# Linear attention in another order within a round, and three loops written out

**Profile.** The page is one execution under the profiler, slowest core; times in us unless marked ns, Lnnn a source line. Parts: engine busy times, 40 slices in busy tenths (PEclk is TensorE's granted clock), DMA queues, the critical chain, the costliest instruction groups (busy, mean ns, idle before and its releaser), DMA issues. The chain is left out here.

```text
span 1671.9 us, 41153 instructions
## 1 busy us (share of the span) xinstructions
PE 1250.0 (75%) x14170; PEld 1015.6 (61%) x14170; DVE 1023.1 (61%) x2496; ACT 804.4 (48%) x2268; POOL 550.7 (33%) x712
## 2 busy tenths in 40 slices
PE   4998996865999067660662999996089189999878
PEld 3786775545999067550551788875079156666656
DVE  5786774532555657641346688875045579999833
ACT  2554442323666056510341555541056079999943
POOL 3222220673445025416451333320734132232200
PEclk8999996887999578855785899996589679999989
DMA  6109600111221320001214000000121310000001
GB/s 206 30 24 155 107 4 1 40 51 56 65 63 54 102 95 20 1 0 44 75 59 170 27 13 12 14 3 1 51 61 57 110 32 11 10 11 10 2 13 38
DMA packets 100757, 79.47 MB, mean 48 GB/s; under 512 B 11504, under 2 KB 94448, under 8 KB 99696
## 3 DMA queue, kind: packets, MB, share of 16 engines
q1 hardware_dynamic: 91632, 58.86, 13.7%
q0 software_dynamic: 8960, 18.43, 3.3%
HBM read 46.71 MB, written 30.55 MB: 46 GB/s over the span
## 5 line engine op out<-in xcount | busy, mean ns | idle before, releaser
L270 ACT ACTIVATE big<-bankS 128x1024 f32<-128x1024 f32 x128 | 131.1, 1024 | 189.5 <-PE bankS L337 189.5
L1363 POOL DMA_INDIRECT outputs<-big,places x152 | 148.0, 974 | 179.7 <-DVE big L1396 173.6
L1413 ACT ACTIVATE key_on<-bankS,b 128x128 f32<-128x128 f32 x528 | 153.3, 369 | 101.4 <-PE bankS L1431 100.1
L1376 DVE COPY big<-w_big 128x512 f32 (+1 forms) x152 | 60.2, 396 | 206.5 <-PEq L1288 85.2
L186 DVE TENSOR_REDUCE xnT<-bankS 128x8 f32<-128x1024 f32 x128 | 156.4, 1222 | 35.3 <-PE bankS L330 35.2
L1431 PE MATMUL bankS<-key_on,big 128*128 128x128 f32 x1056 | 152.6, 286 | 14.8 <-issue 5.8
L330 PE MATMUL bankS<-kz,two 32*128 32x256 f32 x1024 | 154.5, 421 | 9.2 <-ACT two L299 4.9
L551 ACT ACTIVATE big<-big,top 128x128 f32<-128x128 f32 x512 | 152.9, 392 | 2.6 <-DVE top L474 2.6
L337 PE MATMUL bankS<-two 32*128 32x256 f32 x1024 | 148.6, 407 | 4.1 <-issue 3.0
L1431 PEld LDWEIGHTS bankS<-key_on,big 128*128 128x128 f32 x1056 | 134.8, 198 | 26.3 <-issue 19.1
L1280 POOL DMA_INDIRECT rows_in<-key_neg,slots x128 | 124.3, 971 | 70.3 <-issue 37.8
(11 more groups left out here) (294 smaller groups left out, 3138.4 us busy)
## 6 DMA issues: line engine op xcount, KB each, us to landing
big<-rows_in SPq DMA_DIRECT2D x38, 258.0 KB, 2.7
big<-outputs SPq DMA_DIRECT2D x16, 512.0 KB, 4.1
rows_in<-key_neg SPq DMA_DIRECT2D x5, 1548.0 KB, 15.8
ctxT<-in_ctxT SPq DMA_DIRECT2D x96, 64.0 KB, 1.8
w_big<-in_w SPq DMA_DIRECT2D x2, 2304.0 KB, 10.9
w_big<-in_w SPq DMA_DIRECT2D x2, 2048.0 KB, 10.2
outputs<-big,places POOLq DMA_INDIRECT x152
rows_in<-key_neg SPq DMA_DIRECT2D x2, 1032.0 KB, 20.2
```

The costliest lines, as they stand in the source:

```text
L270: nc.scalar.activation(B.probsT[n % 2][:, pair * 1024:(pair + 1) * 1024], ST[:], ACT.Exp).then_inc(expd, 1)
L1363: nc.gpsimd.indirect_dma_start(core.outputs, bass.IndirectOffsetOnAxis(ap=core.places[:, t:t + 1], axis=0), X.y[:, t % 8 * D:(t % 8 + 1) * ...
L1413: last = nc.scalar.activation(X.hT[t.in8 % 4][:, k * P:(k + 1) * P], S[t.slot][:, k * P:(k + 1) * P], w.act, bias=w.b1[:, bass.ds(e * C + ...
```

**Old kernel.**

| | us |
|---|---|
| time, median of 3 runs | 1679.98 |
| lowest and highest run | 1673.68 and 1679.98 |
| the profiled execution's own time | 1673.69 |
| its span | 1671.9 |
| PE busy in the span | 1250.0 (75%) |
| DVE busy | 1023.1 (61%) |
| ACT busy | 804.4 (48%) |
| POOL busy | 550.7 (33%) |

**Computes.**

```python
# layer 1, attention (16 heads of depth 8)
qh = split_heads(layernorm(q @ wq)); kh = split_heads(layernorm(k @ wk)); vh = split_heads(layernorm(v @ wv))
q_prime = relu(qh) + EPS_K
k_prime = (relu(kh) + EPS_K) * em
kv = einsum('bhnd,bhne->bhde', k_prime, vh * em)
z = 1.0 / (einsum('bhnd,bhd->bhn', q_prime, k_prime.sum(axis=-2)) + EPS_K)
att = einsum('bhnd,bhde,bhn->bhne', q_prime, kv, z).reshape(bsz, -1, D_MODEL)
return layernorm(att @ dense_w + dense_b)
# experts, for the token's expert e
y = act(x @ w1[e] + b1[e]) @ w2[e] + b2[e]
# dense part (layer 3 and the shared expert of layer 0)
y = gelu(x @ w1 + b1) @ w2 + b2
# the body of a layer
x = x + tanh(g_xattn[l]) * attention(layernorm(x), ctx_1024)
x = x + tanh(g_ffn[l]) * ffn(layernorm(x))
```

**Modification.** Within a round of the linear attention, VectorE's `mix_kv` (the masking of the K-V products for the attention) goes from the round after to the end of its own round, and `rectify_k` goes ahead of `add_x`; ScalarE takes the root for the output norm ahead of `keep_attT`; TensorE computes `outer` right after `turn_q`, ahead of the next round's projections. The loops of `expert_tiles` (all engines), `feed_forward` and `combine` are written out, and a tile's expert stays in its register until two tiles later.

```diff
@@ -812,19 +812,19 @@
                     stats(t)
                 if here(t - 3):
                     invert_y(t - 3)
-                if here(t - 1):
-                    mix_kv(t - 1)
                 if here(t):
                     invert(t)
                     scale_k(t)
                 if here(t - 1):
                     divide(t - 1)
+                if here(t):
+                    rectify_k(t)
                 if here(t - 3):
                     add_x(t - 3)
                 if here(t - 2):
                     stats_y(t - 2)
                 if here(t):
-                    rectify_k(t)
+                    mix_kv(t)
             dve.wait_ge(stats_new, ROUNDS)
 
         @block.gpsimd
@@ -960,10 +960,11 @@
             for t in STEPS:
                 if here(t):
                     square_q(t)
+                if here(t - 3):
+                    roots_y(t - 3)
                 if here(t - 2):
                     keep_attT(t - 2)
                 if here(t - 3):
-                    roots_y(t - 3)
                     scale_y(t - 3)
                 if here(t):
                     roots(t)
@@ -1045,13 +1046,12 @@
                     finish(t - 2)
                 if here(t):
                     turn_q(t)
+                    outer(t)
                 if here(t + 1):
                     turn_x(t + 1)
                     project(t + 1)
                 if here(t - 1):
                     scramble(t - 1)
-                if here(t):
-                    outer(t)
 
 
 def norm_and_route(nc, sem, core, w):
@@ -1313,15 +1313,9 @@
     def staged(eng, step):
 
         known = {}
-        for c in range(-2, 8):
+        for c in range(-2, tiles + 2):
             step(Tile(0, c), known)
-        with eng.Fori(0, (tiles - 16) // 8) as i:
-            known = {}
-            for u in range(8):
-                step(Tile(i, 8 + u), known)
-        known = {}
-        for c in range(tiles - 8, tiles + 2):
-            step(Tile(0, c), known)
+            known.pop(c - 2, None)
 
     def real(t):
         return not isinstance(t.n, int) or 0 <= t.n < tiles
@@ -1348,11 +1342,8 @@
                 sp.dma_start(X.rows[:, t.four * 4 * RW:(t.four + 1) * 4 * RW].rearrange("p (j d) -> p j d", d=RW),
                              rows(rows_in, t)).then_inc(rows_landed[t.four], 16)
 
-            for c in (0, 4, 8, 12):
+            for c in range(0, tiles, 4):
                 load(Tile(0, c))
-            with sp.Fori(0, (tiles - 16) // 8) as i:
-                load(Tile(i, 16))
-                load(Tile(i, 20))
 
         @block.gpsimd
         def _(pool):
@@ -1461,7 +1452,7 @@
 
         @block.vector
         def _(dve):
-            with dve.Fori(0, loads // 2) as i:
+            for i in range(loads // 2):
                 for u in range(2):
                     c, batches = u % copies, [(i * (2 // copies) + u // copies) * EIGHT + j for j in range(EIGHT)]
                     dve.wait_ge(landed[u], i * 16 + 16)
@@ -1524,7 +1515,7 @@
             for s in (hidden_out, y_read, y_ready):
                 sp.sem_inc(s, CREDIT)
             if out is not None:
-                with sp.Fori(0, NBLK) as i:
+                for i in range(NBLK):
                     sp.wait_ge(added, i * X + X)
                     sp.dma_start(out[bass.ds(i * BLOCK, BLOCK)].rearrange("n p d -> p n d"),
                                  tile_of(core.x, i, BLOCK * D).rearrange("p (n d) -> p n d", d=D)).then_inc(stored, 16)
@@ -1532,7 +1523,7 @@
 
         @block.tensor
         def _(pe):
-            with pe.Fori(0, NBLK // 2) as i:
+            for i in range(NBLK // 2):
                 for j in range(2 * X + 1):
                     e, half = j % X, j // X
                     for c in range(C):
@@ -1558,7 +1549,7 @@
 
         @block.scalar
         def _(act):
-            with act.Fori(0, NBLK // 2) as i:
+            for i in range(NBLK // 2):
                 for j in steps():
                     e = j % X
 
@@ -1573,7 +1564,7 @@
         def _(dve):
             if rest is not None:
                 rest(dve)
-            with dve.Fori(0, NBLK // 2) as i:
+            for i in range(NBLK // 2):
                 for j in steps():
                     e, half = j % X, j // X
                     dve.wait_ge(y_ready, i * (2 * X) + j + 1 + CREDIT)
```

**Forecast.** It took TensorE to bound the expert stages except at loop edges, and engine round trips the linear attention; 13 + 2 + 3 = 18 us off runs of 1673.7 to 1680.0 gave 1659 us, 1647 to 1672 in 8 of 10.

**After the run.** New time over old: 0.9858, so faster.

| | before | after |
|---|---|---|
| time, median (us) | 1678.87 | 1653.04 |
| lowest and highest run | 1673.68 and 1679.98 | 1651.61 and 1658.70 |
| the profiled execution's own time | 1673.69 | 1658.7 |
| its span | 1671.9 | 1656.9 |

The ratio is 0.9858, 95% interval 0.9827 to 0.989: 1.4% faster, 25.8 us by the medians of four runs each. The two profiles are only 15.0 us apart, so they were cut into stages, each from the start of its norm (first VectorE instruction of line 86) to the next one's. By this cut the linear attention lasts from 582.0 to 723.5 us before.

A forecast was written before the change was run, and what follows sets the result against it.

The forecast's parts named there:

- The edge was priced at 1.2 us from layer 0 and counted 13 times: Expert tile loops: an iteration of 8 tiles took 16.33 us against 15.12; written out, 13 iterations give 15.6 us at most.
- the term for layer 1: Expert tiles of layer 1: smaller tiles may be held by the scatters themselves, so 13 us counted of 15.6 at most.
- the expert stages are bound by TensorE: Expert stages: TensorE sets a steady pace, 1.89 us a tile inside an iteration, except at the edges of the engine loop.
- The branch, the refilled pipeline and the expert registers: Expert tile loops: the three things an iteration pays 1.2 us for, the registers being read again; written out, this goes away.
- The dense part of layer 3 gains nothing: Dense part of layer 3: no gain, since its chain goes straight from one iteration's last matmuls into the next's first.
- 2 us for the additions and shorter ends: Additions of expert outputs, which wait for DMA, and the shorter ends: 2 us off together.
- The linear attention, 0.3 us a round, 3 in all: Linear attention rounds: attention matmuls and root start earlier, GpSimd's wait stays; 0.3 us a round, some 3 us in 8 rounds.
- The strongest way to the other side: Linear attention and written-out programs: serial mix_kv costs 16 us, instruction stalls cancel the edges' gain; 1690 us; slower: 0.07.
- The sum: Whole kernel: 13 + 2 + 3 = 18 us off, from runs between 1673.7 and 1680.0.

**Why the prediction was right in its direction and range, and where its terms missed.**

**The main cause** is the loop edges of the expert tiles, and in them VectorE's program alone. With only the tiles written out the three expert stages, from first to last scatter, fell from 278.4 to 257.6 us in sum (256.9 with the whole change); with VectorE's loop put back into the changed kernel they were at 279.4, and with TensorE's and ScalarE's loops put back instead at 257.4. Over all ten profiles the sum lies at 276.5 to 280.6 us in the four kernels with VectorE's loop, and at 256.8 to 257.6 in the four without it and without repeated reads. VectorE copies each tile's expert weights, and TensorE waits for these copies. At an edge VectorE reads three experts again ahead of its copies: at each of the 13 starts of an iteration, and at the three exits from the loops. TensorE reads no expert at all, and ScalarE reads one per tile in either kernel (152). The trace counts VectorE's register loads in line 1333 before and 1327 after (ns: shortest, median, longest):

```profile
L1333 DVEq TENSOR_LOAD <-tile_expert x200: 298/310/559, 391.4 to 1295.7; - x100
```

```profile
L1327 DVEq TENSOR_LOAD <-tile_expert x152: 298/420/557, 401.7 to 1281.9; - x152
```

48 more loads of 0.31 us, each with 0.19 us of register arithmetic. The written-out kernel with these reads repeated at every eighth tile got back 9.6 us. The other 12.9 of the 22.5 us come with what else VectorE's program does in its loop. One part is the branch. Its record is short (56 ns at the median, 13 times), but what follows comes late: at the ten edges where it goes back, VectorE's next register instruction starts 0.21 to 0.27 us behind the branch's end, and the first register load 0.47 to 0.55 us after the start of the instruction that counts the loop; at the three exits these are 0.03 and 0.16 us. Ten times 0.5 us ahead of the reads makes some 5 us, an estimate from these rows. For the rest there is the arithmetic on the loop's register, and a granted clock of 0.97 in layer 1; two kernels meant to separate the arithmetic did not, so its share stays open.

**The edge was priced at 1.2 us from layer 0 and counted 13 times, 13 us after a cut for layer 1; the tile stages lost 20.8 to 21.5 us.** For layers 0 and 2 the price held: 7.9 + 3.2 = 11.1 us over 10 iterations. The step that failed is the term for layer 1: it was cut to about 1 us (13 less ten times 1.2), "since layer 1's smaller tiles may be held by the scatters themselves", and that stage lost 10.4 us in 3 iterations, the largest share. Its 39 pitches from scatter to scatter averaged 60.98 / 39 = 1.56 us before and 1.30 after, and GpSimd's scatters leave every 1.27 us at best (0.97 busy, 0.30 until the next). So it became bound by the scatters from end to end through the change; before, they ran at that pace only in stretches between the edges. That the expert stages are bound by TensorE holds for layers 0 and 2 (busy 132.35 of 133.61 and 71.45 of 72.71 us after), not for layer 1 (44.65 of 50.61). With half as many matmuls in its tiles as in layer 2 (336 against 637 for 40 tiles) VectorE has less slack to make up a late edge; that is a reading of the trace and was not tested by itself.

About 2 us of the 10.4 are the clock's. Before, TensorE fell to the lower of its two levels in this stage, twice for 3.4 us after several waits in a row, and the granted clock was 0.94; after, it was 1.00. With the new order of the linear attention alone, so with the tile loops in place, the clock stayed at 1.00 too, and the stage lasted 58.99 us instead of 60.98. That leaves 8.4 us, 2.8 for an iteration.

**"The branch, the refilled pipeline and the expert registers":** of these three the registers were right, some half of the cost, and the branch of VectorE counts beside them; TensorE's and ScalarE's branches and refills cost 0.5 us, though TensorE's record of a branch lasted 0.21 us where it went back and 0.08 at an exit. The Trainium skill, in "Runtime: NRT & Kernel Launch", section "Instruction fetch mechanics", says that a taken branch to a target outside the fetched window makes the engine stall on a fetch. No such fetch stands behind the gaps after these branches: between 440 and 530 us, in which VectorE, ScalarE and TensorE each branch back five times in the kernel before, the queues that bring instructions moved one packet (8 KB, at 490.0 us).

**The dense part of layer 3 gains nothing:** right. It went from 78.5 to 78.3 us; written out alone with the additions the kernel took 1.0012 of the time.

**2 us for the additions and shorter ends:** missed. The additions wait for DMA, as the prediction itself said (14.7 us in four waits of VectorE after layer 0's tiles); from last scatter to the next stage they lasted 39.1, 31.8 and 32.7 us before and 39.5, 31.7 and 32.0 after.

**The linear attention, 0.3 us a round, 3 in all:** the mechanism was right, the size off; the rounds got 0.67 us shorter and the stage 5.6, and 5.5 with the new order alone. VectorE's waits in four rounds, before:

```profile
DVE lin L746 <- ACT lin L935: 8.0, 4, 2.0
DVE x L791 <- POOL key_on L869: 4.5, 4, 1.2
DVE lin L774 <- PE bankS L1020: 2.2, 4, 0.6
```

and after (columns: us in total, times, longest; one wait for GpSimd more falls into the stretch):

```profile
DVE lin L739 <- ACT lin L930: 6.2, 4, 1.6
DVE x L791 <- POOL key_on L869: 5.8, 5, 1.2
```

The wait for a root only moved, to the second root, and became 0.44 us shorter, as foreseen; what was not counted is the wait of line 774 for the attention matmuls, 2.2 us in four rounds. It ended because mix_kv, and with it these matmuls, now come ahead of the next round's stats and no longer behind them. rectify_k, 0.27 us longer after the change, takes a part back. The granted clock in these rounds rose from 0.88 to 0.97; how much of the gain is the clock's was not separated.

**The strongest way to the other side,** mix_kv serial at the end and 16 us more, did not come: mix_kv left the round's middle as it entered its end, and the written-out tiles of layer 0 kept the 1.89 us that a tile took inside an iteration before.

**The sum** was 18 us, measured 25.8; the time, 1653.04 us, lies in the range of 1647 to 1672, 6 us below the 1659 that were forecast. The terms erred the same way for the tiles and the linear attention, and the 2 us of the additions, which did not come, partly made up for it by luck.

**What to carry to other kernels.**

Price a loop's edge in each stage that has one, since the same edge can cost most where the tile is shortest: 1.1 us in the long tiles here, 2.8 in the short ones without the clock's share. The edges of other engines may cost nothing, as those of TensorE and ScalarE here. Look for the engine whose program feeds the others and reads registers from memory at the edge; putting the loop back for one engine at a time finds it. Where an untouched stage varies by 12 us from profile to profile, compare stages, not totals.

**What the runs showed of the hardware that was not expected.**

The first attention, the same in all kernels, lasted 243.6 to 255.7 us. Between 60 and 250 us its DMA queue moved 12.35 MB in some 26,000 packets; their time took 39.4% of the 16 DMA engines' span there in the shorter profile (before) and 44.5% in the longer (after). While they ran, TensorE stood still several times without another engine that held it up (<- issue). Its waits from 140 to 225 us, before:

```profile
PE bankA L355 <- issue: 3.9, 1, 3.9
PE bankS L337 <- issue: 3.0, 2, 1.7
PE bankO L380 <- issue: 0.7, 1, 0.7
```

and after, with one more stop of 3.3 us:

```profile
PE bankO L380 <- issue: 4.8, 2, 3.3
PE bankA L355 <- issue: 3.9, 1, 3.9
PE bankS L337 <- issue: 3.0, 2, 1.5
```

No run tried why the engine stands still there, but the traces point at its instructions. In all ten profiles TensorE had 43 stops of over 1 us between 140 and 225 us, and each ended 2.4 to 3.5 us after a packet of 16 KB had started on a queue that brings instructions (q8). In the kernel before these packets started at 142.8, 154.6 and 165.3 us, and TensorE went on at 145.4, 157.2 and 168.4; eight more of them in this time brought no such stop.

VectorE's rectify_k (line 806) took 0.41 us before and 0.68 after, without a change of its own: after the change it starts while GpSimd's product of line 867 is under way (649.98 to 651.25 us) and ends 0.29 us behind it, alike in five of the eight rounds.

```profile
650.86 0.68 DVE L806 TENSOR_SCALAR big<-big 128x512 f32<-128x512 f32 x1
```

The Trainium skill, in "SBUF — State Buffer", section "Who interferes with whom", says that a tensor_scalar in a two-port mode shares a port pair with GpSimd, and that whoever comes second waits for the whole instruction of the other. The 0.68 us agree with it; the 0.41 us before do not, since there the instruction (640.09 us) lay wholly within GpSimd's tensor_scalar of line 861 (639.29 to 640.96 us). No run here tested it by itself, and GpSimd's spans in a profile are rough.
